# The second attention's mask: added by VectorE in place instead of by TensorE products

**Profiler page.** The page is one execution under the profiler, slowest core; times in us unless marked ns, Lnnn a source line. Parts: engine busy times, 40 slices in busy tenths (PEclk is TensorE's granted clock), DMA queues, the critical chain, the costliest instruction groups (busy, mean ns, idle before and its releaser), DMA issues.

```text
span 333.0 us, 5337 instructions; the slowest of 8 cores (329.6 to 333.0 us)
## 1 busy us (share of the span) xinstructions
PE 285.1 (86%) x1896; PEld 224.1 (67%) x1896; DVE 206.5 (62%) x548; ACT 160.1 (48%) x334; POOL 139.2 (42%) x101
## 2 busy tenths in 40 slices
PE   1085689979989898999996999998989996899996
PEld 0032465669956686776584999996875764478885
DVE  5988646958767845243487877777786785451211
ACT  0587266344213456734752555543313655276651
POOL 2010255107420542500445987876407500069970
PEclk9999599997999999999999999999998999999999
DMA  6999964553400000000143565437073000468400
GB/s 171 245 274 339 307 191 143 147 108 96 142 0 2 0 0 2 2 1 1 50 142 85 167 184 167 128 107 273 1 232 149 0 2 0 144 239 297 176 1 16
DMA packets 13566, 39.38 MB, mean 118 GB/s; under 512 B 2603, under 2 KB 4139, under 8 KB 13323
## 3 DMA queue, kind: packets, MB, share of 16 engines
q1 hardware_dynamic: 13539, 39.04, 38.1%
HBM read 38.90 MB, written 0.13 MB: 117 GB/s over the span
## 4 chain that ended last, share of the span: by engine, by line
PE 65%; DVE 16%; DMA 5%; SPq 5%; issue 4%; ACT 3%; POOL 1%; DVEq 0%; POOLq 0%
PE ps L1019 14%; PE ps L1031 8%; PE ps L1291 7%; PE ps L838 6%; DMA big<-in_Wo 5%; SPq L372 5%; PE ps L1307 4%; PE ps L1131 3%; PE ps L1174 2%; PE ps L1164 2%; DVE h_hi L1754 2%; PE ps L1150 2%; DVE ps L1750 2%; PE ps L1213 2%; DVE small L1748 2%
## 5 line engine op out<-in xcount | busy, mean ns | idle before, releaser
L450 POOL TENSOR_TENSOR rounded<-raw,rounded 128x768 fp32r<-128x768 f32 (+1 forms) x43 | 74.0, 1733 | 77.0 <-ACT rounded L527 53.6
L1019 PE MATMUL ps<-x_hi,rounded 128*128 128x256 f32 x312 | 52.5, 291 | 1.3 <-POOL rounded L450 0.7
L1019 PEld LDWEIGHTS ps<-x_hi,rounded 128*128 128x128 f32 x312 | 43.6, 195 | 2.2 <-POOL rounded L450 1.0
L527 ACT CAST rounded<-raw 128x768 fp32r<-128x768 f32 (+1 forms) x43 | 33.6, 794 | 21.8 <-PE ps L1031 16.4
L1031 PE MATMUL ps<-rounded,h_hi 128*128 128x256 f32 x172 | 29.4, 294 | 5.4 <-DVE h_hi L1754 5.4
L653 ACT ACTIVATE small<-ps 128x256 f32<-128x256 f32 x43 | 16.5, 384 | 35.5 <-PE ps L1019 35.4
L838 PE MATMUL ps<-zero,ident 128*128 128x512 bf16 x126 | 33.4, 422 | 0.0
L1019 PE MATMUL ps<-x_lo,rounded 128*128 128x256 f32 x156 | 31.9, 286 | 0.1
L1031 PEld LDWEIGHTS ps<-rounded,h_hi 128*128 128x128 f32 x172 | 23.8, 193 | 7.9 <-DVE h_hi L1754 6.2
L1748 DVE TENSOR_TENSOR small<-ps,small 128x256 f32<-128x256 f32 x43 | 18.0, 420 | 17.4 <-ACT small L653 11.0
L443 POOL TENSOR_TENSOR rstd<-rtmp,neghalf 128x2 f32<-128x2 f32 (+1 forms) x5 | 4.0, 804 | 52.3 <-DVE rtmp L1347 28.7
(11 more groups left out here) (317 smaller groups left out, 603.7 us busy)
## 6 DMA issues: line engine op xcount, KB each, us to landing
raw<-in_moe_w SPq DMA_DIRECT2D x35, 384.0 KB, 3.5
big<-in_moe_w SPq DMA_DIRECT2D x10, 768.0 KB, 7.2
raw<-in_moe_w SPq DMA_DIRECT2D x6, 768.0 KB, 7.3
big<-in_Wo SPq DMA_DIRECT2D x1, 2048.0 KB, 17.6
raw<-in_moe_w SPq DMA_DIRECT2D x8, 256.0 KB, 2.7
big<-in_WuqT SPq DMA_DIRECT2D x1, 768.0 KB, 11.6
big<-in_w1T SPq DMA_DIRECT2D x1, 704.0 KB, 7.3
big<-in_w3T SPq DMA_DIRECT2D x1, 704.0 KB, 10.0
```

Of the source, the lines that this page charges most:

```text
L450: G.tensor_tensor(w_lo[n % SPLIT][:, 0:width], raw[:, n % RAW, 0:width], w_hi[n % SPLIT][:, 0:width].bitcast(F32), ALU.subtract).then_inc( ...
L527: A.copy(w_hi[n % SPLIT][:, 0:width], raw[:, n % RAW, 0:width]).then_inc(sem("w_hi_made"), 1)
L1019: ins = pe.matmul(ps[:, c % GU, j * T:(j + 1) * T], w[j][:, k, :], v[:, k, :], start=(i == 0), stop=(i == len(passes) - 1))
```

**Timings so far.**

| | before |
|---|---|
| median of 3 runs | 335.0 us (334.68 to 336.77) |
| profiled execution | 334.81 us, span 333.0 us on core 7 (cores 329.6 to 333.0) |
| busy share of the span: TensorE, weight loads, VectorE, ScalarE, GpSimd | 86%, 67%, 62%, 48%, 42% |
| second attention's eight score groups, 108.2 to 148.5 us: TensorE, VectorE, ScalarE, GpSimd busy | 36.86, 18.74, 23.03, 15.05 of 40.3 us |
| the rest of that attention, 148.5 to 163.0 us: TensorE, VectorE busy | 13.94, 4.97 of 14.5 us |
| granted TensorE clock in both stretches | 1.00 |

**Task.**

```python
# q = layernorm(x), kv = ctx (256 x 256 per sequence), seg_id = token ids; b = 4, lq = lk = 256, H = 16, HD = 128, R = 64
kv_c = kv @ W_kvc                                   # 64 wide
q_c = q @ W_dq                                      # 96 wide
scores = (einsum('bhqd,bkhd->bhqk', q_nope, k_nope) + einsum('bhqr,bkr->bhqk', q_rope, k_rope)) * scale
good = (k_ids <= qs) & (k_ids >= qs - LOOKBACK)     # LOOKBACK = 8
scores = where(good[:, None, :, :], scores, -1e30)
attn = softmax(scores)
out = einsum('bhqk,bkhd->bqhd', attn, v).reshape(b, lq, H * HD) @ W_o
```

**Change tried.** In the second attention, the mask product of every score block is left out, and the third product closes the block's accumulation. VectorE instead adds 1e30 times the mask to the group's four blocks (128 x 1024 elements, in PSUM, in place, the 128 x 256 mask repeated over the four blocks), waits for that, and then takes the minimum as before. The scaled identity `posid16` and its making go. The third layer's causal mask keeps its products.

```diff
-        negid16, posid16 = (sb(n, [P, P], BF16) for n in ("negid16", "posid16"))
+        negid16 = sb("negid16", [P, P], BF16)
...
                         for j, (q, k) in enumerate(((q_hi, KT_hi), (q_hi, KT_lo), (q_lo, KT_hi))):
-                            pe.matmul(o, q[:, (2 * g + h // 2) % 4, h % 2, tt * P:(tt + 1) * P], k[:, :],
-                                      start=(j == 0), stop=False)
-                        ins = pe.matmul(o, posid16[:, :], out01[:, tt, :], start=False, stop=True)
+                            ins = pe.matmul(o, q[:, (2 * g + h // 2) % 4, h % 2, tt * P:(tt + 1) * P], k[:, :],
+                                            start=(j == 0), stop=(j == 2))
                     ins.then_inc(sem("attn_s_ready"), 1)
...
-            ch.do(V.tensor_scalar(posid16[:, :], ident16[:, :], -NEG, None, ALU.mult))
...
                     dve.wait_ge(sem("attn_s_ready"), i + 1)
                     if i >= 2:
                         dve.wait_ge(sem("attn_e_ready"), i - 1)
+                    banks = ps[:, b:b + 2, :].rearrange("p a (h s) -> p (a h) s", h=2)
+                    ch.do(V.scalar_tensor_tensor(banks, out01[:, i % 2, :].unsqueeze(1).to_broadcast([P, 4, S]), -NEG, banks,
+                                                 ALU.mult, ALU.add))
+                    ch.sync()
                     V.tensor_reduce(mxq[:, i % 2, :].rearrange("p (a h) -> p a h", a=2),
                                     ps[:, b:b + 2, :].rearrange("p a (h s) -> p a h s", h=2), AX.X, ALU.min
                                     ).then_inc(sem("attn_max_ready"), 1)
```

**Predicted.** TensorE was taken as the busiest engine, 36.86 of 40.3 us, setting most turns' pace except where VectorE holds one. Turns of +0.8, to about +1.4, then -0.5 us and later absorption net about +1.0 us: 336.0 us, range 334.2 to 338.8.

**Outcome.** The kernel now needs 1.2% more time.

| | before | after |
|---|---|---|
| median | 335.34 us (334.68 to 336.77, 4 runs) | 339.38 us (339.04 to 340.01, 4 runs) |
| ratio, 95% interval | | 1.0118 [1.0084, 1.0151] |
| profiled execution: span, slowest core | 333.0 us, core 7 | 337.3 us, core 3 (all: 331.0 to 337.3) |
| mean granted TensorE clock of the cores | 0.979 to 0.99 | 0.96 to 0.99 |
| second attention, from its first scores to the end of its output products, by core | 54.7, 54.9 us (two cores), 56.1 to 56.4 us (six) | 56.9, 57.0 us (two cores), 58.6 to 60.2 us (six) |

The change made the kernel 1.2% slower: 4 us where 1 us was forecast. On the slowest cores of the two traces the attention begins at 108.2 us in both and takes 59.0 us in place of 54.7 us. That is the whole difference of their spans, 337.3 and 333.0 us.

A forecast was written before the change was run, and what follows sets the result against it.

The forecast's parts named there:

- The price of the addition: VectorE's operation over 1024 columns ahead of each minimum: 1.25 us, with 0.05 us of wait 1.3 us a group, 10.4 us in all.
- The price of a mask product: Each of 32 dropped products saves TensorE 0.12 us: 0.48 us a group, 3.8 us over eight groups.
- The sum by turns: Costs and savings followed through the second attention's turns, counting only what they don't hide: net about +1.0 us at its end.
- The third group's scores: They wait for GpSimd's low parts behind the first group's minimum, exp and rounding: +1.3 - 0.5, about +0.8 us.
- the turn that hangs on VectorE: Turn 4, where TensorE idled 0.75 us for the normalization: longer VectorE chain and remaining delay bring it to about +1.4 us.
- The forecast's own terms for these turns: Turn 5's output products hide VectorE: -0.5 us; in turns 6 and 7 some 0.4 us comes through, paid by 0.48 saved.
- The step that failed: After the attention: the layers behind it move along with its about +1.0 us, giving 336.0 us.
- The rival that was named: Addition comes through in every turn, normalization sitting behind it: 10.4 less 3.8 us remain, 341.6 us; slower by over 1%: 0.16.

**Why the prediction was wrong.**

**The main cause.** The change made the kernel 4.0 us slower (335.34 to 339.38 us, ratio 1.0118 [1.0084, 1.0151]) because it lengthened two waits of TensorE, and TensorE's clock fell to half in or behind them. The wait ahead of the third group's scores grew from 2.07 to 4.06 us, and the one ahead of turn 5's spreading, which waits for VectorE's normalization of the turn before, from 0.75 to 2.02 us. With nothing but 24 unread products of zeros put into these waits and the one of turn 4, and the chains of VectorE and GpSimd untouched, the changed kernel took 334.92 us, ratio 0.9962 [0.9933, 0.9991] to the kernel before. The granted clock was 0.50 from 118 to 122 us after the change, behind a wait of 4.06 us; it was 1.00 in the same place with the wait filled.

The Trainium skill, in "TensorE: Matmul & The Clock Gate", section "HAM oscillation — how this bites in real kernels", tells of a kernel whose waits between bursts of products throw TensorE back to half its clock each time, so that the next burst starts slow. This trace agrees for the changed kernel's slowest core: the third group's scores, first behind the wait, start at 0.50, where 2 us hold ten products in place of sixteen. The waits in that section's example are of 3 to 5 us; here shorter waits, of 2.06 to 2.10 us, were already followed by a fall on six of eight cores before the change, and a wait of 2.07 us was not on the two others.

**Step by step.** A core "falls" when its granted clock goes from 1.00 to 0.50.

- *The price of the addition* (estimated 1.25 us from a short operation of the same kind and from the minimum): right, 1.23 us.
- *The price of a mask product* (0.12 us, 3.8 us in all): nearly right. Before the third group's scores only 0.3 us of the forecast 0.5 us came back, because VectorE was not free sooner. With the products alone left out, the attention at full clock was 3.2 us shorter.
- *The sum by turns* (about +1.0 us at the end of the attention): the total is right at full clock, in part by luck. From the attention's first scores to its end, cores whose clock never fell took 54.6 to 54.9 us before and 55.6 to 55.9 us with the change and filled waits. The third group's scores came 1.0 us later (0.8 forecast), the turn that hangs on VectorE brought it to 1.9 us (1.4 forecast; TensorE's idle time there went from 0.75 to 2.02 us), and the turns behind it gave back 0.9 us. The forecast's own terms for these turns give back 0.5 us and twice 0.08 us, which leaves 0.7 us and not the 1.0 us it wrote; so one wait put too small, a return put too small and this rounding up met at the measured 1.0 us. The addition put in alone, with the products kept, gave 340.98 us and an attention of 59.7 to 61.6 us, so it does not come through in every turn: of its 10.4 us it put some 3.5 us on a core, an estimate that takes 59.7 us less one fall of 1.5 us and less the 54.7 us of before.
- *The step that failed*: from 1.0 us more in the attention to 336.0 us, with every term priced at full clock, so that what longer waits do to TensorE's clock was put at nothing. The granted clock of 1.00 was read off the one core whose trace had been opened. On six of the eight cores the clock already fell to half once in the kernel before, at 1.5 us each (56.2 against 54.7 us of attention). The change made that a longer stretch of half clock on seven cores of eight and added a second fall on six. The attention then took 56.9 to 60.2 us, and the kernel goes by its slowest core: 59.0 us against 54.7 us on the slowest cores of the two profiles.
- *Why the filled kernel is even a little faster than before*: the filling takes away the fall that the kernel before had on six cores as well. That this shows in the whole time is likely and not resolved: with that wait filled, the kernel before took 334.66 us, ratio 0.9979 [0.9944, 1.0014]. Between the two filled kernels, so at held clock, the change costs 1.1 us of the attention (55.7 against 54.6 us) and nothing in the time that these runs resolve.
- *The rival that was named* (the addition comes through in all eight turns, 341.6 us) gave a time not far off for a reason that did not hold. With the addition in the last three groups only, the attention was 0.9 us shorter than before, and the time the same, ratio 1.0003 [0.9983, 1.0023]. Those turns absorb most of it.

**What each wait is worth.** With the wait ahead of the third group's scores alone filled, the changed kernel took 337.26 us, ratio 1.0049 [1.0020, 1.0077]. So the fall behind that wait makes about half of the loss from 334.92 to 339.38 us, and the fall behind the wait for the normalization, ahead of turn 5's spreading, about the other half.

**What stays open.** Why a wait of 2.0 us ahead of turn 5's spreading is followed by a fall on some cores and not on others. With the addition put in and the mask products kept, one core of eight fell there. With the products gone it was six of eight, in the changed kernel and in the changed kernel with the earlier wait filled. Leaving the products out without the addition added no fall. So the missing products may have a part. But where they were kept, the one core that fell was the only one whose clock had not fallen earlier in the attention, while with the change six cores fell twice; and these are single profiles of eight cores. The share of the products is not shown.

**What to carry to other kernels.**

Before moving work off TensorE, list its waits on every core and not only on the slowest, with the granted clock behind each: here two waits grew by 2.0 and 1.3 us, which cost 1.1 us of the attention at full clock and 4.3 us between the slowest cores of the two profiles, because the products behind them ran at half clock. Where the wait can't be shortened and a bank is free, products of zeros placed inside it can keep the clock up; here they turned a loss of 1.2% into no loss. They are to be tried on the kernel before first: with its own wait filled it took 334.66 us, against 334.92 us of the changed kernel with filled waits, so the change itself gained nothing. A change by turns belongs in the turns where the receiving engine has slack: in the last three groups alone it shortened the attention by 0.9 us, though not the kernel's time (ratio 1.0003 [0.9983, 1.0023]).

**What the hardware showed unexpectedly.**

The same wait was followed by a fall of the clock on some cores and not on others. With the wait ahead of the third group's scores filled and the one of turn 5 at 2.02 us, the clock of six cores fell and that of two did not in the same execution, which gave attentions of 57.2 to 57.4 us and 55.6 us. So cores that run the same program differed by 1.6 us for that alone. With the addition put in and the mask products kept, one core even came out of a wait of 3.34 us at 1.00, where seven others fell. And products of zeros held the clock: it fell on none of the eight cores in the attention where they filled all three waits.
